# A mixture-of-experts stage: second-layer weights gathered tile by tile, and their product in twelve float32r passes

## The diff under test

Each tile now brings its own 1 MB of second weights by an indirect DMA on GpSimd's queue into one of two buffers (`w2_raw`); the first tile's are loaded by SyncE. The second weights of the experts are no longer kept in SBUF. A partition now holds four neighbouring rows of W2 (`(p k) f`), so that its part is one stretch of memory; the first hidden rows and the first bias are permuted to match, by a strided read of PSUM and a strided transpose. For each tile ScalarE makes the high part of the weights in two halves of 128x1024 and the high part of the 128x512 activations; VectorE makes the low part of the first half of the weights and of the activations, GpSimd that of the second half. The second layer is then 12 float32r matmuls (low x high, high x low, high x high, for each of four blocks) in place of 4 float32 ones.

```diff
--- before.py
+++ after.py
@@ -1219,10 +1219,9 @@
 
 
 def load_expert(queue, d, t, e):
-    by_row = [d[w][e].rearrange("(k p) f -> p k f", p=P) for w in ("L0_ffn_W1", "L0_ffn_W2", "L0_ffn_W3")]
+    by_row = [d[w][e].rearrange("(k p) f -> p k f", p=P) for w in ("L0_ffn_W1", "L0_ffn_W3")]
     queue.dma_start(t["w1_low"][:, e, :, :].bitcast(F32), by_row[0]).then_inc(t["w1_loaded"][e], 16)
-    queue.dma_start(t["w2"][:, e, :, :], by_row[1]).then_inc(t["expert_loaded"][e], 16)
-    queue.dma_start(t["w3"][:, e, :, :], by_row[2]).then_inc(t["expert_loaded"][e], 16)
+    queue.dma_start(t["w3"][:, e, :, :], by_row[1]).then_inc(t["expert_loaded"][e], 16)
 
 
 def w1_first(act, t, e):
@@ -1270,6 +1269,8 @@
         def _(sp):
             for e in range(AHEAD):
                 load_expert(sp, d, t, e)
+                if e == 0:
+                    sp.dma_start(t["w2_raw"][0][:, :, :], d["L0_ffn_W2"][0].rearrange("(p k) f -> p k f", p=P)).then_inc(t["w2_of_first"], 16)
 
         @block.gpsimd
         def _(pool):
@@ -1281,7 +1282,8 @@
         def _(pe):
             pe.wait_ge(b12_loaded, 32)
             for k in range(2 * FH // P):
-                mm = pe.transpose(ps[2][:, k * NE:(k + 1) * NE], b_raw[:, k * P:(k + 1) * P], t["ident"][0:NE, 0:NE])
+                rows = b_raw[:, k:FH:4] if k < 4 else b_raw[:, k * P:(k + 1) * P]
+                mm = pe.transpose(ps[2][:, k * NE:(k + 1) * NE], rows, t["ident"][0:NE, 0:NE])
             mm.then_inc(b12_turned, 1)
             pe.wait_ge(chosen_made, 1)
             flat = chosen16[:, :, :].rearrange("p b e -> p (b e)")
@@ -1371,7 +1373,10 @@
             dve.tensor_reduce(owner[:, :], reached[:, :, :], AX.X, ALU.add)
             dve.tensor_scalar(base[:, :], base[:, :], float(P), None, ALU.mult)
             dve.drain()
-            dve.tensor_scalar(t["owner"][:, :], owner[:, :], float(NE - 1), None, ALU.min)
+            dve.tensor_scalar(owner[:, :], owner[:, :], float(NE - 1), None, ALU.min)
+            dve.drain()
+            dve.tensor_copy(t["owner"][:, :], owner[:, :])
+            dve.tensor_scalar(t["w2_row"][:, :], owner[:, :], float(P), ids_p[:, 0:1], ALU.mult, ALU.add)
             dve.tensor_tensor(place[:, :, :], place[:, :, :], base[:, :].unsqueeze(1).broadcast_to([P, B, NE]), ALU.add)
             dve.drain()
             dve.tensor_tensor(place[:, :, :].rearrange("p b e -> p (b e)"), place[:, :, :].rearrange("p b e -> p (b e)"), ps[0][:, 0:P], ALU.add)
@@ -1418,6 +1423,10 @@
         rows_t = [[sb(f"expert_rows_t_{part}_{u}", [P, KT, P], F32R) for part in ("high", "low")] for u in range(2)]
         hidden1, hidden2 = ([sb(f"hidden{n}_{u}", [P, FH]) for u in range(2)] for n in (1, 2))
         hidden1_t, hidden2_t = ([sb(f"hidden{n}_t_{u}", [P, 4, P]) for u in range(2)] for n in (1, 2))
+        hidden1_high, hidden1_low = ([sb(f"hidden1_t_{part}_{u}", [P, 4, P], F32R) for u in range(2)] for part in ("high", "low"))
+        w2_raw, w2_high, w2_low, w2_loaded = t["w2_raw"], t["w2_high"], t["w2_low"], t["w2_loaded"]
+        w2_high_made, w2_begun_low_made, w2_end_low_made, h1_high_made, h1_low_made = (
+            sem(n) for n in ("w2_high_made", "w2_begun_low_made", "w2_end_low_made", "h1_high_made", "h1_low_made"))
         rows_bank, turn1_bank, turn2_bank, layer1_bank, layer2_bank, layer3_bank = ps[0:6]
         rows_loaded, stored = ([sem(f"{n}_{u}") for u in range(U)] for n in ("expert_rows_loaded", "expert_stored"))
         rows_turned, rows_copied, h1_made, h1_kept, h1_turned, h1_done, h2_made, h2_kept, h2_turned, h2_done, out_made, out_copied = (
@@ -1442,15 +1451,45 @@
 
         @block.gpsimd
         def _(pool):
-            for n in range(TILES):
+            by_row = d["L0_ffn_W2"].rearrange("e (p k) f -> (e p) (k f)", p=P)
+
+            def gather_rows(n):
                 if n >= U:
                     pool.wait_ge(rows_turned, n - U + 1)
                 pool.indirect_dma_start(rows[n % U][:, :], None, d["x_mid"].rearrange("b p e -> (b p) e"),
                                         bass.IndirectOffsetOnAxis(ap=t["row_of"][:, n:n + 1], axis=0)).then_inc(rows_loaded[n % U], 16)
-                if n < NE:
-                    high, low = (t[f"w1_{part}"][:, n, :, :].bitcast(F32) for part in ("high", "low"))
-                    pool.wait_ge(t["w1_high_made"], n + 1)
-                    pool.tensor_tensor(t["w1_low"][:, n, :, :], low, high, ALU.subtract).then_inc(t["w1_low_made"], 1)
+
+            def gather_w2(n):
+                if n >= 2:
+                    pool.wait_ge(w2_begun_low_made, n - 1)
+                    pool.wait_ge(w2_end_low_made, n - 1)
+                pool.indirect_dma_start(w2_raw[n % 2][:, :, :].rearrange("p k f -> p (k f)"), None, by_row,
+                                        bass.IndirectOffsetOnAxis(ap=t["w2_row"][:, n:n + 1], axis=0)).then_inc(w2_loaded[n % 2], 16)
+
+            def w1_rest(e):
+                pool.wait_ge(t["w1_high_made"], e + 1)
+                high, low = (t[f"w1_{part}"][:, e, :, :].bitcast(F32) for part in ("high", "low"))
+                pool.tensor_tensor(t["w1_low"][:, e, :, :], low, high, ALU.subtract).then_inc(t["w1_low_made"], 1)
+
+            def w2_end_rest(n):
+                pool.wait_ge(w2_high_made, 2 * n + 2)
+                pool.tensor_tensor(w2_low[n % 2][:, 2:4, :], w2_raw[n % 2][:, 2:4, :], w2_high[n % 2][:, 2:4, :].bitcast(F32), ALU.subtract)\
+                    .then_inc(w2_end_low_made, 1)
+
+            for n in range(U):
+                gather_rows(n)
+                if n == 0:
+                    w1_rest(0)
+                if n == 1:
+                    gather_w2(n)
+            for n in range(TILES):
+                if n + 1 < NE:
+                    w1_rest(n + 1)
+                w2_end_rest(n)
+                if n + 2 < TILES:
+                    gather_w2(n + 2)
+                if n + U < TILES:
+                    gather_rows(n + U)
 
         @block.tensor
         def _(pe):
@@ -1491,13 +1530,16 @@
                                    start=(i == 0), stop=(i == len(products) - 1))
                 mm.then_inc(h1_made, 1)
 
-            def second_layer(n, expert):
-                pe.wait_ge(h1_done, n + 1)
+            def second_layer(n):
+                pe.wait_ge(h1_low_made, n + 1)
+                pe.wait_ge(w2_begun_low_made, n + 1)
+                pe.wait_ge(w2_end_low_made, n + 1)
                 if n >= 1:
                     pe.wait_ge(h2_kept, n)
-                for k in range(4):
-                    mm = pe.matmul(layer2_bank[:, :], hidden1_t[n % 2][:, k, :], t["w2"][:, bass.ds(expert, 1), k, :].rearrange("p a f -> p (a f)"),
-                                   start=(k == 0), stop=(k == 3))
+                high, low = hidden1_high[n % 2], hidden1_low[n % 2]
+                products = [(part, k, w) for k in range(4) for part, w in ((low, w2_high[n % 2]), (high, w2_low[n % 2]), (high, w2_high[n % 2]))]
+                for i, (part, k, w) in enumerate(products):
+                    mm = pe.matmul(layer2_bank[:, :], part[:, k, :], w[:, k, :], start=(i == 0), stop=(i == len(products) - 1))
                 mm.then_inc(h2_made, 1)
 
             def third_layer(n, expert):
@@ -1515,11 +1557,11 @@
                 if n < TILES:
                     if n < NE:
                         pe.wait_ge(t["w1_low_made"], n + 1)
-                        pe.wait_ge(t["expert_loaded"][n], 2 * 16)
+                        pe.wait_ge(t["expert_loaded"][n], 16)
                     experts[n] = pe.value_load(t["owner"][0:1, n:n + 1], min_val=0, max_val=NE - 1)
                     first_layer(n, experts[n])
                 if 1 <= n <= TILES:
-                    second_layer(n - 1, experts[n - 1])
+                    second_layer(n - 1)
                 if n < TILES:
                     turn_first(n)
                 if n + 1 < TILES:
@@ -1536,10 +1578,24 @@
             def first_gelu(n, expert):
                 act.wait_ge(h1_turned, n + 1)
                 if n >= 2:
-                    act.wait_ge(h2_made, n - 1)
+                    act.wait_ge(h1_low_made, n - 1)
                 for k in range(4):
                     ins = act.activation(hidden1_t[n % 2][:, k, :], turn1_bank[:, k * P:(k + 1) * P], ACT.Gelu, bias=t["b12"][:, k, bass.ds(expert, 1)])
                 ins.then_inc(h1_done, 1)
+                if n >= 2:
+                    act.wait_ge(h2_made, n - 1)
+                act.wait_ge(h1_done, n + 1)
+                act.activation(hidden1_high[n % 2][:, :, :], hidden1_t[n % 2][:, :, :], ACT.Copy).then_inc(h1_high_made, 1)
+
+            def w2_first(n):
+                if n >= 2:
+                    act.wait_ge(h2_made, n - 1)
+                if n == 0:
+                    act.wait_ge(t["w2_of_first"], 16)
+                else:
+                    act.wait_ge(w2_loaded[n % 2], 16 * ((n + 1) // 2))
+                for k in (0, 2):
```

(27 more changed lines are left out.)

## What the kernel has to compute

```python
B, S, D = (16, 128, 256)   # as the kernel lays the tokens out
H = 512; NE = 8; TOPK = 2
gate_logits = jnp.einsum('bsd,dn->bsn', x, Wg) + bg
gate_weights = jax.nn.softmax(gate_logits, axis=-1)
topv, topi = jax.lax.top_k(gate_weights, TOPK)
h = jax.nn.gelu(jnp.einsum('bsd,ndh->nbsh', x, W1) + b1[:, None, None, :], approximate=False)
h = jax.nn.gelu(jnp.einsum('nbsh,nhf->nbsf', h, W2) + b2[:, None, None, :], approximate=False)
eo = jnp.einsum('nbsf,nfd->nbsd', h, W3) + b3[:, None, None, :]
comb = jnp.sum(jax.nn.one_hot(topi, NE, dtype=x.dtype) * topv[..., None], axis=-2)
out = jnp.einsum('nbsd,bsn->bsd', eo, comb)
```

## Where the time went without the edit

| | before |
|---|---|
| median of 3 runs | 1531.58 us (1531.34 to 1536.09) |
| the profiled execution, its own time | 1540.8 us |
| its span | 1539.0 us |
| mean granted TensorE clock over the span | 0.922 |
| experts stage in the trace | about 590 to 905 us from the span's start |
| TensorE busy in the span | 1311.3 us (85%) |
| VectorE, ScalarE, GpSimd busy in the span | 1002.6, 642.2, 458.8 us |

### Its profile

How to read it: one execution, slowest core, us unless ns; L and a number is a source line. 1 busy time by engine, 2 the same in 40 slices (tenths; PEclk the granted TensorE clock), 3 DMA queues, 4 the chain that set the end, 5 groups by cost and what they waited for, 6 DMA issues and landing times. The chain is left out here.

```text
span 1539.0 us, 29834 instructions
## 1 busy us (share of the span) xinstructions
PE 1311.3 (85%) x9313; PEld 890.4 (58%) x9313; DVE 1002.6 (65%) x3430; ACT 642.2 (42%) x1429; POOL 458.8 (30%) x619
## 2 busy tenths in 40 slices
PE   3568999999999945999999955788899975899997
PEld 1345666666665523666666633456666643788886
DVE  6468888888888543333333333688888752778886
ACT  2124555555554521322222323366666542443331
POOL 2243443433432003411111014666655320101100
PEclk8668999999999965999999986799999996899999
DMA  3343443443433135611111114965455321200000
GB/s 102 63 78 55 79 78 62 86 69 69 85 59 47 19 122 202 206 35 35 35 35 35 28 39 98 175 132 130 120 124 119 90 62 26 73 1 15 15 1 28
DMA packets 165946, 112.78 MB, mean 73 GB/s; under 512 B 32786, under 2 KB 155922, under 8 KB 165664
## 3 DMA queue, kind: packets, MB, share of 16 engines
q1 hardware_dynamic: 146816, 96.63, 28.4%
q0 software_dynamic: 3408, 9.31, 2.5%
q10 hardware_dynamic: 15568, 4.93, 1.5%
HBM read 46.48 MB, written 12.45 MB: 38 GB/s over the span
## 5 line engine op out<-in xcount | busy, mean ns | idle before, releaser
L931 ACT ACTIVATE first_probs<-pair 128x512 f32<-128x512 f32 x320 | 188.9, 598 | 159.7 <-PE pair L446 155.3
L1095 DVE CUSTOM_DVE_ANT_0 first_masked<-bank,kept_mask_q 128x256 bf16<-128x256 f32 x512 | 189.5, 416 | 18.7 <-PE bank L431 18.2
L431 PE MATMUL bank<-kept_stack_cross 96*128 96x256 bf16 x768 | 151.8, 281 | 18.5 <-DVE first_negmax_x L1095 9.7
L446 PE MATMUL pair<-kept_stack_cross 98*128 98x256 bf16 x768 | 148.4, 275 | 2.1 <-ACT second_probs L1983 1.9
L1499 PE MATMUL pair<-kept_w,experts_hidden_t 128*128 x312 | 141.8, 598 | 0.0
L1983 ACT ACTIVATE second_probs<-pair 128x512 f32<-128x512 f32 x192 | 111.9, 596 | 71.1 <-PE pair L446 68.8
L1541 ACT ACTIVATE experts_hidden_t<-bank,kept_b 128x128 f32<-128x128 f32 x156 | 44.8, 369 | 166.6 <-PE bank L1472 166.5
L431 PEld LDWEIGHTS bank<-kept_stack_cross 96*128 96x128 bf16 x768 | 65.7, 100 | 69.2 <-issue 23.2
L1448 POOL DMA_INDIRECT experts_expert_rows<-x_mid,kept_row_of x39 | 37.2, 955 | 213.6 <-PE bank L1464 186.3
L439 PE MATMUL pair<-kept_mask_t,kept_ident 128*128 128x512 bf16 x256 | 98.2, 383 | 1.2 <-ACT first_probs L931 1.2
L446 PEld LDWEIGHTS pair<-kept_stack_cross 98*128 98x128 bf16 x768 | 73.9, 99 | 42.2 <-ACT second_probs L1983 4.3
(11 more groups left out here) (459 smaller groups left out, 3156.4 us busy)
## 6 DMA issues: line engine op xcount, KB each, us to landing
kept_stack_self<-first_parts_a SPq DMA_DIRECT2D x128, 64.0 KB, 3.2
kept_w<-in_L_ffn_W SPq DMA_DIRECT2D x8, 1024.0 KB, 8.5
kept_stack_self<-second_parts_a SPq DMA_DIRECT2D x128, 64.0 KB, 3.7
kept_stack_cross<-first_parts_x_k SPq DMA_DIRECT2D x96, 64.0 KB
kept_stack_cross<-first_parts_x_q SPq DMA_DIRECT2D x96, 64.0 KB
kept_stack_cross<-second_parts_x_k SPq DMA_DIRECT2D x96, 64.0 KB
kept_stack_cross<-second_parts_x_q SPq DMA_DIRECT2D x96, 64.0 KB
expert_out<-experts_expert_done SPq DMA_DIRECT2D x39, 128.0 KB, 1.7
```

The lines of the kernel that those rows point to most:

```text
L431: mm = pe.matmul(out, q, k, start=mask is None, stop=True, skip_group_check=True)
L446: mm = pe.matmul(out, k, q, start=mask is None, stop=True, skip_group_check=True)
L931: act.activation(probs[i % RING][:, :], key_bank[i % 2][:, :], ACT.Exp, scale=att.scale).then_inc(probs_made, 1)
L1095: ins = dve.tensor_tensor_reduce(masked[(2 * i + a) % 16][:, :], score_bank[i % 2][:, a * D:(a + 1) * D], t["mask_q"][:, a, :], -1.0, 3.0e ...
```

## On the chip

Change in run time: -1.7%.

| | before | after |
|---|---|---|
| median | 1533.84 us, 4 runs (1531.34 to 1536.19) | 1512.51 us, 4 runs (1511.22 to 1514.97) |
| ratio, 95% interval | | 0.9832 (0.9811 to 0.9852) |
| span of the profiled execution | 1539.0 us | 1513.2 us |
| one tile in the steady stretch | 7.65 us | 6.96 us |
| tiles 0 to 8 (first hidden copy of tile 0 to that of tile 8) | 61.3 us | 64.6 us |

The kernel became 1.7% faster. The last two rows are read from the starts of VectorE's copy of the first layer's product, one a tile: before at 598.13, 659.39 and 888.79 us (tiles 0, 8, 38), after at 595.24, 659.83 and 868.63 us.

The account below looks back on a forecast made before the run. TensorE, busy 40.00 of 40.00 us, was taken as the bound of the experts stage. From 1531.6 us, 26 us saved and 2 us taken back gave 1507.6 us; predicted 1507.5 us, range 1500 to 1524.

Parts of the forecast that it names:

- The bound and the saving per tile: Experts stage: TensorE always busy; second layer falls from 3.43 to 2.76 us, saving 0.67 us a tile, 26 us.
- The other engines in the steady stretch: Experts stage: added work brings ScalarE to 4.9, GpSimd about 4.3, VectorE about 4.4 us a tile, all under 6.97.
- The longer chain GELU, high part, low part: Ahead of the second layer: about 2.6 us, fits in the 3.8 us TensorE spends on other work.
- The gather as the danger: Second weights' gather takes 11 us: period 8.25 us instead of 7.64, time 1555 us; slower was given 0.10.
- The cost at the start: Gather waits and the start, where GpSimd has both subtractions: a few us perhaps, 2 us taken back.

## Afterwards

### Why the prediction was right, and the term that was too small

**The main cause.** The kernel became faster, ratio 0.9832 (0.9811 to 0.9852), because TensorE, which bounds this stage, spends less time on the second layer: twelve float32r passes 0.23 us apart hold it for 2.75 us a tile, the four float32 matmuls held it for 3.43 us, and a tile takes 6.96 us in place of 7.65. With the float32 product put back and all gathers and splits kept, the kernel took as long as before (ratio 1.0017, 0.9996 to 1.0039) at 7.65 us a tile. With the shape of the new product alone, twelve float32r passes on first weights that were already in SBUF and no gather or split for the second layer, it took 1506.92 us, ratio 0.9826 (0.9789 to 0.9863), at 6.94 us a tile. The passes are enough for the gain, and the rest of the change gives none on balance.

**The bound and the saving per tile: right.** The forecast read from the timeline that TensorE was busy all the time, that a tile took 7.64 us and that the new passes would start as far apart as those of the first layer. It forecast a period of 6.97 us; it is 6.96. The Trainium skill, FP8 and Floating Point Precision, section TensorE Precision Notes, says that true float32 is four passes through the array; the trace comes near it: a block of 512 columns costs 3.43/4 = 0.86 us in float32 and 0.23 us in one float32r pass, a ratio of 3.7. So three float32r passes undercut one float32 matmul by a fifth, not more.

**The other engines in the steady stretch: right.** The forecast was 4.9 us a tile for ScalarE, 4.4 for VectorE, 4.3 for GpSimd, against 4.8, 4.6 and 4.4 in the trace. The longer chain GELU, high part, low part fits behind TensorE's other work: the low part was done at 735.30 us and the second layer started at 736.19.

**The gather as the danger: not borne out.** It was named as the strongest way to a slower kernel (11 us a gather, 1555 us). The gathers landed 5.8 us after their issue in the median and 8.7 us at most, and ScalarE waited 3.7 us in the whole stage for gathered weights, though the transfers rose from 34 to 194 GB/s.

**The cost at the start: mis-sized.** The forecast took 2 us back for the start and for small waits. It gave GpSimd about 4.3 us a tile and named the start, where GpSimd has a second subtraction, as a place of waiting, but did not add that subtraction up: by its own terms 4.3 + 2.35 = 6.65 us a tile, just under the 6.97 us of the forecast period. In the trace the first eight tiles took 64.6 us, 3.3 more than before and about 9 more than at the new period (8 x 6.96 = 55.7). The same kernel without GpSimd's subtraction for the first weights went through them in 55.3 us; with the passes of the new product alone on the old kernel it was 56.0.

Two things make up most of the 9 us. The larger is GpSimd's own round: while it makes both low parts, it needs 8.17 us a tile (two subtractions of 2.38 us, two gather issues of 0.96 and 1.38, and 1.08 us of rest behind its own instructions), and from the fourth tile to the seventh none of its rows names a wait for another engine. TensorE's first layer needs the one low part and its second layer the other, so the four steps from the fourth tile to the eighth take 32.7 us in place of 27.8, 4.8 us more. This pace did not follow TensorE: with the float32 product put back, where TensorE needs 7.65 us a tile, it was 8.17 us again while experts were loaded. With the subtraction for the first weights moved to VectorE a tile still took 8.02 us, but there by a wait for the moved subtraction, so that run does not decide.

The smaller thing is that GpSimd's and VectorE's SBUF subtractions hold each other up. In the first tile VectorE's subtraction for the weights took 4.53 us in place of 1.23, and the tile 9.08 us. With GpSimd's subtraction for the second weights starting later the tile took 6.81 us, and without the one for the first weights 6.37, so 2.3 to 2.7 us go there. From the third tile to the seventh VectorE's subtraction for the activations took 2.6 to 2.7 us in place of 0.69, but from the fourth on its end falls inside GpSimd's round; what the hold-up adds to that round is 0.43 us on one gather issue, less than 2 us of the 4.8 (estimated, four times 0.43). The rest, under 2 us in the second and third tile, was not divided. No run took out the hold-up and left GpSimd's work as it is, so this division rests on the rows. In the steady stretch, where GpSimd is not full, the hold-up costs time if it falls at the wrong place: when one more wait put GpSimd's subtraction just ahead of VectorE's in every tile, VectorE's took 2.32 us throughout, the period was 7.87 us, and the one run took 1542.31 us, 0.4 us above the slowest run of the kernel before on that chip (1530.79 to 1541.88 us).

**The account.** By the traces: 229.4 - 208.8 = 20.6 us saved in tiles 8 to 38, 3.3 us lost in tiles 0 to 8, 17.3 us in all. The spans of the two profiled executions differ by 25.8 us. The other 8.5 us lie ahead of the first tile (2.9 us) and behind the last (5.6 us). A second profile of the changed kernel differs from the first by 2.3 us ahead of the stage and by 2.4 us behind it, with only 0.2 us inside it, so the stage is the steady measure. The profiled execution of before took 7.0 us more than the median of its kernel and that of the changed kernel 2.5 us more, which is 4.5 of the 8.5 us; the other 4 us, by which the medians differ more (21.3 us) than the stage (17.3 us), were not settled. The forecast of 1507.5 us (range 1500 to 1524) held with 1512.51 us, a saving of 21.3 us where it had 24; with about 9 us in place of 2 for the start, and the rest of its sum unchanged, it would have said 1515 us.

### What to carry to other kernels

On an engine-bound stretch count what a new form costs on the bounding engine by the step between its starts in the trace, and check the other engines for their work per period; here both came out within a few per cent. Count the start by itself: an engine that has a second job there can become the bound while it lasts. Count for it not only its busy time but the rests behind its own instructions, here 1.08 of 8.17 us, and look whether its rows name any other engine; if none does, it sets the pace. Then ask of every pair of GpSimd and VectorE operations that work on SBUF whether they can fall together, most of all where one engine has two of them back to back: a sum of busy times does not show it, and the row to look for is an elementwise operation several times longer than its own kind. If they must share a stage, an order in which GpSimd's runs while VectorE reads PSUM is worth trying; in the steady tiles of the changed kernel it does so for the most part and costs nothing, but no run here tried such an order at the start.

### What the runs showed of the hardware

- A VectorE subtraction of two SBUF tiles (128x512) that takes 0.69 us alone takes 2.3 to 2.7 us when a 2.4 us subtraction of GpSimd is running as it starts, and ends about 0.55 us behind GpSimd's: it gets next to nothing until GpSimd is done. It goes the other way as well: GpSimd's subtraction grew from 2.38 to 3.32 us when it started (630.84) with 1.08 us of VectorE's (630.70 to 631.92) still to run. The Trainium skill, GPSIMD Engine Reference, section 1 (Specifications), says that GpSimd shares its SBUF interfaces with VectorE, with contention for VectorE instructions that have two SBUF inputs; the traces agree.
- VectorE's copy out of PSUM (128x512) took 0.69 us beside a running GpSimd subtraction, as it does alone.
- GpSimd's issue of an indirect DMA took about 0.95 us, also when one of VectorE's SBUF subtractions started 0.12 us behind it (issue at 734.49, subtraction at 734.61, issue 0.96 us). When one was already running, the issue grew by a little less than what that one had left: 1.38 us with 0.56 us left (621.34), 1.43 us with 0.60 us left (634.93, in the kernel with the subtraction for the first weights moved to VectorE).
